# Sandwich layer: gate/up in one pass over both halves of tokens, wider scatters, tap products on GpSimd

## The diff under test

Gate/up makes one pass: each group's coefficients are used for both halves at once (four tiles a group), so `coef` keeps four groups instead of 34, and `gmm`, `gzp`, `gzs` exist per half. A buffer of `gact` holds 128 rows of both halves; a scatter writes 2 KB rows to one `act_d`, always 128 of them (short groups are filled up with spare places). There are still four buffers, now twice as large, and three of `gsil`. Taps and powers come in one load, and their product moves from VectorE to GpSimd; copies of moments and features are shared between ScalarE and VectorE. The first constants are loaded ahead of the residual of the attention part. In the down part the first half's rows are read after the last scatter, and six of the eight groups' coefficients are built between the moments of the zones; the other two stay between the matmuls of groups 2 and 4. The last four token blocks are turned by halves of the model dimension, each half behind its own two loads.

```diff
+    spare = AREA
     for g, rows in enumerate(gate["rows"]):
-        n = (len(rows) + 1) // 2
-        g_idx[:n, 2 * g] = down["where"][rows[:n]]
-        g_idx[:len(rows) - n, 2 * g + 1] = down["where"][rows[n:]]
+        places = np.concatenate([down["where"][rows], spare + np.arange(256 - len(rows))])
+        spare += 256 - len(rows)
+        g_idx[:, 2 * g:2 * g + 2] = places.reshape(2, 128).T
...
-    return np.stack([np.repeat(cp[t], 4, axis=1) for cp in (gate_cp, up_cp)], axis=2).reshape(NGG, 80, 512)
+    taps = [np.repeat(cp[t], 4, axis=1) for cp in (gate_cp, up_cp)]
+    return np.ascontiguousarray(np.concatenate(taps + [_consts()["g_pow"]], axis=2))
...
-    act_d = [nc.dram_tensor(f"act_d{g}", [AREA, 512], BF16) for g in range(2)]
+    act_d = nc.dram_tensor("act_d", [AREA + 512, 1024], BF16)
...
+                    y.dma_start(out=gmom[:, :], in_=g_mom_d[:, :]).then_inc(gm_ld, 16)
+                    y.dma_start(out=gtp[0][0:80, :], in_=g_tp_d[0, :, :]).then_inc(gt_ld[0], 16)
+                    for i in range(2):
+                        y.dma_start(out=gsup[i][:, :], in_=g_sup_d[i, :, :]).then_inc(gs_ld[i], 16)
+                    for i in range(4):
+                        y.dma_start(out=gmat[i][:, :], in_=g_mat_d[i, :, :]).then_inc(gb_ld[i], 16)
...
+            def fillers(g, k):
+
+                if k % 2 == 0 and g + 1 < NGG:
+                    return [("ft", k // 2, g + 1)]
+                return [("sc", tg, z) for z in range(1, NZ) for tg in range(2)
+                        if k == 3 and g == FIRSTS[z] - 3 + tg]
...
+                    out += [("mom", tg, z) for z in range(NZ)] + [("sc", tg, 0), ("ft", tg, 0)]
+                for g in range(NGG):
+                    for k in range(4):
+                        out += fillers(g, k)
...
             UNIT = unit_numbers()
-            BY_ACT = [u[0] == "ft" or (u[0] in ("dmom", "dsc") and u[2] % 2 == 0) for u in UNIT]
+            BY_ACT = [(u[0] == "ft" and (u[1] == 0 or u[2] % 3 != 2)) or
+                      (u[0] in ("mom", "dmom", "dsc") and u[2] % 2 == 0) for u in UNIT]
...
+            def early_weights(z):
+
+                return z if z < 6 else None
...
+                        if g + 4 < NGG:
+                            group_mats(g + 4)
+                        if g + 1 in FIRSTS[1:NZ - 1]:
+                            super_mats(FIRSTS.index(g + 1) + 1)
+                        if g == 12:
                             down_weights(0)
+                            down_weights(1)
+                        if g == 14:
                             down_taps(0)
-                    for g in range(NGG):
-                        if g + 4 < NGG:
-                            group_mats(NGG + g + 4)
-                        if g + 3 in FIRSTS[1:-1]:
-                            super_mats(NZ + FIRSTS.index(g + 3) + 1)
-                        if g == 2:
-                            for j in range(4):
-                                y.wait_ge(scat[j], 16 * (2 * NGG // 4))
-                            edge_rows(0)
-                        if 2 <= g < 18 and g % 2 == 0:
-                            zone_rows(0, (g - 2) // 2)
-                    y.wait_ge(b_mm, 4 * 2 * NGG)
-                    down_mask(0)
-                    down_mask(1)
-                    down_weights(1)
-                    down_taps(1)
-                    down_trans(1)
+                            down_taps(1)
+                        if g == 16:
+                            down_mask(0)
+                            down_mask(1)
+                        if g in (18, 20):
+                            down_trans((g - 18) // 2)
+                        if 22 <= g < 30 and g % 2 == 0:
+                            k = (g - 22) // 2
+                            y.dma_start(out=dmom[:, k * 2048:(k + 1) * 2048],
+                                        in_=d_mom_d[:, k * 2048:(k + 1) * 2048]).then_inc(dm_ld, 16)
                     for j in range(4):
-                        y.wait_ge(scat[j], 16 * NGG)
+                        y.wait_ge(scat[j], 16 * NGG // 2)
+                    for z in range(8):
+                        zone_rows(0, z)
+                        if z == 0:
+                            down_taps(2)
+                            down_weights(2)
+                            down_mask(2)
+                        if z in (2, 3, 4):
+                            down_taps(z + 1)
+                            down_weights(z + 1)
+                            down_mask(z + 1)
+                    edge_rows(0)
                     edge_rows(1)
+                    for g in (6, 7):
+                        down_taps(g)
+                        down_weights(g)
+                        down_mask(g)
                     for g in range(NDG):
-                        if g + 2 < NDG:
-                            down_taps(g + 2)
-                            down_weights(g + 2)
                         down_trans(g + 2)
-                        if g + 2 < NDG:
-                            down_mask(g + 2)
                         y.wait_ge(raw_mm, g + 1)
                         zone_rows(1, g)
...
+                    def tap_products(g):
+                        p.wait_ge(gt_ld[g % 3], 16 * (g // 3 + 1))
+                        if g >= 2:
+                            p.wait_ge(c_mm, g - 1)
+                        p.tensor_tensor(gtd[g % 2][0:80, :].rearrange("p (m r) -> p m r", m=2),
+                                        gtp[g % 3][0:80, 0:512].rearrange("p (m r) -> p m r", m=2),
+                                        AP(gtp[g % 3], 512, [[768, 80], [0, 2], [1, 256]]),
+                                        ALU.mult).then_inc(td_ev, 1)
+
+                    def scatter(r):
+                        p.wait_ge(a_ev, 2 * r + 2)
+                        p.indirect_dma_start(out=act_d[:, :],
+                                             out_offset=bass.IndirectOffsetOnAxis(ap=idx[:, r:r + 1], axis=0),
+                                             in_=at[:, r % 4 * 1024:r % 4 * 1024 + 1024], in_offset=None
+                                             ).then_inc(scat[r % 4], 16)
...
+                    tap_products(0)
+                    tap_products(1)
+                    for g in range(NGG):
+                        scatter(2 * g)
+                        if g + 2 < NGG:
+                            tap_products(g + 2)
+                        scatter(2 * g + 1)
+                        if g in (24, 26):
+                            down_products((g - 24) // 2)
+                    for g in range(2, NDG):
+                        down_products(g)
...
+                    def combine(g, rt, tg):
+                        n = 4 * g + 2 * rt + tg
                         if rt == 0:
                             copied(t, UNIT[("ft", tg, g)])
+                        if n % 4 == 0:
                             t.wait_ge(r_ev, g + 1)
                         if n >= 2:
                             t.wait_ge(s_ev, n - 1)
                         for w, acc in ((0, pg[n % 2]), (1, pu[n % 2])):
                             if w == 1 and n >= 2:
                                 t.wait_ge(a_ev, n - 1)
-                            c0 = g * 512 + w * 256 + rt * sizes(g)[0]
-                            t.matmul(acc[0:m, :], coef[:, c0:c0 + m], zs[(tg * NGG + g) % 3][:, :],
+                            c0 = g % 4 * 512 + w * 256 + rt * 128
+                            t.matmul(acc[:, :], coef[:, c0:c0 + 128], zs[tg][:, g % 3 * 512:g % 3 * 512 + 512],
                                      start=True, stop=True).then_inc(b_mm, 1)
 
...
+                    for z in range(NZ):
+                        moments(1, z)
+                    zone_sum(1, 0)
+                    features(1, 0)
+                    for g in range(NGG):
+                        for k in range(4):
+                            combine(g, k // 2, k % 2)
+                            for u in fillers(g, k):
+                                unit(u)
+                            if k == 1 and g + 2 < NGG:
+                                weights(g + 2)
+
                     for tg in range(2):
-                        for g in range(NGG):
...
+                        for z in range(8):
+                            if tg == 0 and early_weights(z) is not None:
+                                for j in range(3):
+                                    down_weights(early_weights(z), j)
+                            down_moments(tg, 2 * z)
+                            down_moments(tg, 2 * z + 1)
+                            if tg == 0 and early_weights(z) is not None:
+                                for j in range(3, 6):
+                                    down_weights(early_weights(z), j)
                         for g in range(NDG):
                             cell_sums(tg, g, 0)
                             cell_sums(tg, g, 1)
                             for q in range(9):
```

(186 more changed lines are left out.)

238 lines of the change are left out of this document (84 added, 154 removed).

## The computation

```python
x: [4, 2048, 2048] f32
h = layernorm(x)
qkv = h @ w_qkv.T + b_qkv                       # 16 heads of 128, causal softmax attention
x = x + layernorm(attention(qkv) @ w_out.T + b_out)
h = layernorm(x)

# FFN: 2048 -> 8192 -> 2048; each weight matrix is a cubic (Catmull-Rom) spline through
# 130156 control points, sampled at out*in evenly spaced places t:
i, f = floor(t), t - floor(t)
w = 0.5 * (2*p1 + (p2-p0)*f + (2*p0-5*p1+4*p2-p3)*f**2 + (3*p1-p0-3*p2+p3)*f**3)  # p0..p3 = cp[i-1..i+2]
inter = silu(h @ gate_w.T) * (h @ up_w.T)
x = x + layernorm(inter @ down_w.T)

```

## Where the time went without the edit

| what | value |
|---|---|
| time, median of 3 runs | 1644.64 us (1643.29 to 1655.38) |
| profiled execution, its time | 1642.2 us |
| its span on the slowest core (core 1) | 1640.7 us |
| spans of the 8 cores | 1630.6 to 1640.7 us |
| busy: PE / DVE / ACT / POOL | 1339.1 / 657.0 / 673.6 / 292.2 us |
| DMA | 177.92 MB, mean 108 GB/s |

### Its profile

The page is one execution under the profiler, slowest core; times in us unless marked ns, Lnnn a source line. Parts: engine busy times, 40 slices in busy tenths (PEclk is TensorE's granted clock), DMA queues, the critical chain, the costliest instruction groups (busy, mean ns, idle before and its releaser), DMA issues. The chain is left out here.

```text
span 1640.7 us, 25130 instructions; the slowest of 8 cores (1630.6 to 1640.7 us)
## 1 busy us (share of the span) xinstructions
PE 1339.1 (82%) x8080; PEld 679.0 (41%) x8080; DVE 657.0 (40%) x1126; ACT 673.6 (41%) x875; POOL 292.2 (18%) x221
## 2 busy tenths in 40 slices
PE   2799999999999999998997898376576567788981
PEld 1455555555555555555554443132222223333431
DVE  2643333333333333344443555265363333322334
ACT  1664444444444444355552334254344433222222
POOL 0000000000000000000000222155455664121232
PEclk9999999999999999999997999588788878999995
DMA  8624101231103211017154243366756634575484
GB/s 188 223 107 78 27 8 20 39 65 27 26 2 62 43 27 26 2 26 122 34 81 117 87 129 102 97 192 167 216 141 198 193 100 130 198 244 191 152 291 160
DMA packets 87702, 177.92 MB, mean 108 GB/s; under 512 B 21612, under 2 KB 63384, under 8 KB 78364
## 3 DMA queue, kind: packets, MB, share of 16 engines
q1 hardware_dynamic: 59836, 121.59, 23.5%
q0 software_dynamic: 27744, 54.73, 17.4%
HBM read 171.90 MB, written 37.75 MB: 128 GB/s over the span
## 5 line engine op out<-in xcount | busy, mean ns | idle before, releaser
L546 PE MATMUL pq<-x2T,wqk 128*128 128x512 bf16 x1536 | 362.0, 379 | 0.0
L865 DVE TENSOR_REDUCE nmax<-pscore 128x1 f32<-128x256 f32 (+7 forms) x128 | 173.6, 1356 | 223.4 <-PE pscore L741 223.1
L546 PE MATMUL pq<-wvsb,x2T 128*128 128x512 bf16 x1024 | 244.6, 382 | 0.0
L831 ACT COPY probsT<-ptrans 128x1024 bf16<-128x1024 bf16 (+3 forms) x128 | 109.1, 852 | 237.1 <-PE ptrans L747 235.5
L1347 POOL DMA_INDIRECT act_d<-gact,idxsb x136 | 173.6, 1276 | 168.6 <-DVE gact L1761 141.2
L546 PEld LDWEIGHTS pq<-x2T,wqk 128*128 128x128 bf16 x1536 | 142.3, 98 | 136.3
L840 ACT ACTIVATE probs<-pscore,nmax 128x256 bf16<-128x256 f32 (+7 forms) x128 | 156.3, 1221 | 39.7 <-PE ptrans L747 22.7
L546 PEld LDWEIGHTS pq<-wvsb,x2T 128*128 128x128 bf16 x1024 | 96.0, 99 | 94.4 <-issue 3.5
L1476 PE MATMUL pu<-gzs,coef 128*123 128x512 bf16 (+9 forms) x136 | 63.7, 468 | 87.2 <-DVE gact L1761 86.9
L1761 DVE TENSOR_TENSOR gact<-gsil,pu 123x512 bf16<-123x512 bf16 (+9 forms) x136 | 92.0, 683 | 105.8 <-DMA act_d<-gact,idxsb 75.6
L1640 ACT ACTIVATE gsil<-pg 123x512 bf16<-123x512 f32 (+9 forms) x136 | 81.5, 600 | 100.2 <-DVE gact L1761 77.8
(11 more groups left out here) (135 smaller groups left out, 1615.7 us busy)
## 6 DMA issues: line engine op xcount, KB each, us to landing
xt<-x_row SPq DMA_DIRECT2D x16, 1024.0 KB, 6.1
wqk<-wqk POOLq DMA_DIRECT2D x16, 1024.0 KB, 10.3
act<-act_d SPq DMA_DIRECT2D x32, 384.0 KB
dtr<-d_tr SPq DMA_DIRECT2D x16, 608.0 KB, 7.9
wvsb<-wv POOLq DMA_DIRECT2D x4, 2048.0 KB, 16.0
xtD<-x_row SPq DMA_DIRECT2D x8, 1024.0 KB, 8.9
xmid<-xtD SPq DMA_DIRECT2D x8, 1024.0 KB, 6.0
dlr<-d_lr SPq DMA_DIRECT2D x8, 768.0 KB, 9.3
```

The costliest lines, as they stand in the source:

```text
L546: mm = t.matmul(pq[n % 2][:, :], lhs, rhs, start=(hc == 0), stop=(hc == 15))
L831: s.copy(PT[n % 2][:, 0:w], pt[:, 0:w]).then_inc(t1_ev, 1)
L865: v.tensor_reduce(nm[:, n % 2:n % 2 + 1], ps[:, 0:w], op=ALU.max, axis=AX.X, negate=True).then_inc(mx_ev, 1)
```

## Expected

Gate/up was taken to be limited by scatters and their buffers; 110 saved there, 35 given back in the down part and 3 saved on the last rows make 78 us less: 1566 us, 8 times in 10 between 1530 and 1605.

## Timing with the edit

Change in run time: +7.3%.

The kernel takes 1764.64 us after the change (median of 4 runs, 1764.4 to 1765.47) against 1643.97 us before (median of 4 runs, 1640.87 to 1655.38): a ratio of 1.0728, with a 95% interval of 1.0681 to 1.0775. It is slower by about 121 us, where 78 us less was forecast. The profiled execution's slowest core (core 0) has a span of 1763.8 us; over the cores the spans are 1754.3 to 1763.8 us.

The account below looks back on a forecast made before the run.

Parts of the forecast that it names:

- The limit before, scatters and their four buffers: Gate/up before the change: products wait until the scatter of four tiles earlier has landed; 306 us for 136 tiles.
- The ring's round: Gate/up before: landing, product, issue and scatter instruction make some 10 to 11 us for four tiles, about the rate seen.
- the stage's busiest steady engine: Gate/up before: VectorE, needing 0.68 us for the product of a tile, against 2.25 us taken per tile.
- whether VectorE and ScalarE would bind: Gate/up after: both busy about 4 us a group, against 5.7 us a group, so they don't bind first.
- gate/up saves about 110 us: Gate/up: four buffers hold two groups, a round takes 11.5 us, so 195 us for 34 groups instead of 306.
- a Pool multiply: Gate/up after: one item in the 11.5 us round, beside 8 us landing, two products and the issue.
- The part given back in the down stage: Down stage: exposed last landing and first read, plus six groups' weights in the moments, give back about 35 us.
- The moments with the weights among them: Down stage: six groups' weights, six steps each, 2 us apart, stand in the moments stage; moments some 80 us.
- the eight groups: Down stage: eight groups of 8 us and two sets of weights, another 80 us after the moments.
- The front of the stage: Before gate/up's first group: both halves' moments cost a few microseconds more; constants loaded earlier give back 8 of 25 us.
- The last rows turned by halves: The last rows, turned by halves, save about 3 us.
- The rival named: 2 KB scatters land twice as slowly, rows read back expose another 30 us: about 1690 us; slower given 0.02.

## Afterwards

### Why the prediction was wrong

The forecast was 1566 us, between 1530 and 1605 us; 1764.64 us was measured, slower and not faster. The main cause is the place of one instruction in GpSimd's queue. The tap product for group g+2, 1.27 us long, stands behind a scatter that must wait for VectorE's products of group g, while PE may not go on to the second half of group g before it has done the weights of g+2 from that product. All engines so ran in one ring, 11.1 us a group. With the product one group earlier in the same queue, and nothing else changed, the kernel took 1558.93 us; it is the mended variant of the points below.

- **The limit before, scatters and their four buffers, was read rightly for one half of the stage only.** VectorE's products sat idle 75.6 us until a scatter of four tiles earlier had landed, but only 10.0 us of that in the first pass (1066 to 1228 us). There VectorE sat idle 53.5 us in front of the tap product itself, for a load of powers. This is the tap product of 1066 to 1228 us (busy us, mean ns; idle before):

```profile
...
L1734 DVE TENSOR_TENSOR gtd<-gtap,gpow 80x512 bf16<-80x512 f32 x31 | 21.3, 686 | 56.6 <-DMA gpow<-g_pow 53.5 <-remote 3.1
...
```

and this the product's wait for scatters over the whole span (us in total, times, longest):

```profile
...
DVE gact L1761 <- DMA act_d<-gact,idxsb: 75.6, 39, 4.5
...
```

So this constants' product was in the way of the main stream before the change too, in VectorE's queue behind a load. The products' wait for scatters is gone in the changed kernel and, but for 9.0 us, in the mended variant; the wait for the load is gone as well (1.8 us in the changed kernel). No run separates the two gains. The ring's round was put at 10 to 11 us for four tiles, about the rate seen; the rate seen, 306 us for 136 tiles, is 9.0 us for four. VectorE was also called the stage's busiest steady engine: of 306 us it was busy 139.6, PE 195.1 and GpSimd 172.8 us. The prediction tested whether VectorE and ScalarE would bind, and the edge that failed runs between the other two.

- **The step that failed: gate/up saves about 110 us, since one round of the ring of buffers takes 11.5 us for two groups, with "a Pool multiply" in it.** The multiply was entered as time to add, 1.3 us, and not as an instruction with a place in a queue, behind a wait that its reader on PE was needed to end. Gate/up, first to last product, did not fall from 304.3 us but rose to 377.2 us. PE's idle time before the weights was 162.9 us, in a stage where GpSimd is busy for 108.4 of 373 us. As long as the product stood on VectorE, it was issued for group g+3, a group earlier relative to PE's need. With the two instructions exchanged, the product ahead of one scatter, the kernel took 1642.03 us, 122.6 us less; with GpSimd's queue as it is and PE's weights matmuls two tiles later, it took 1639.93 us in one run. The page "PSUM — Partial Sum Buffer" of the Trainium skill says, under "Engine vs sequencer instructions", that the queues of ScalarE, VectorE and GpSimd are strict FIFO. The trace agrees: in each round the product starts within 0.1 us of the end of the scatter ahead of it, and PE waited for it 33 times.
- **The loss feeds on itself through the clock.** With PE idle for about 5 us in every 11, its granted clock in the stage is 0.73 to 0.74, and its matmuls' busy time in it is 208.1 us; in the mended variant the clock is 0.99 and the busy time of the stage 147.4 us. There the wait for the product is 155.9 us shorter and PE's busy time 60.7 us shorter, together more than the 205.7 us that came back; some went to other waits. The clock was no cause of its own: it rose when only the order was changed.
- **The product being slower on GpSimd is not the main reason.** It takes 1.27 us there and 0.69 us on VectorE; as long as the ring is closed the difference, 0.58 us in each of 34 rounds, makes 20 us as an estimate. The page "GPSIMD Engine Reference" of the Trainium skill, section "3.1 Elementwise — side-by-side cycle accounting", has an add of two tensors about 2 times slower there than on VectorE; the trace agrees roughly, at 1.8 times for this multiply. But with the product back on VectorE, a group ahead, the kernel took 1556.76 and 1557.26 us, within 2 us of the mended GpSimd variant.
- **The part given back in the down stage, about 35 us, was right in kind and too small.** It measured 43.9 us. The moments with the weights among them were put at 80 us and took 100.3 us (last product to first cell sums, 1450.4 to 1550.7 us), at a granted clock of 0.62; the eight groups were put at 80 us and took 77. With the weights of groups 1 to 7 put back between the matmuls of the group before, the kernel took 1745.64 us, 19.0 us less, and 20.1 us of the stretch went; the other 23.8 us are mostly the last scatter's landing and the reading back, which a second pass used to hide (10.2 us before the first moment and 11.7 us of waits for rows after it).
- **The front of the stage** was to cost a few microseconds and give back 8; the first product starts 5.5 us later than before.
- **The last rows turned by halves, 3 us forecast, gave nothing that shows:** from the last down moment to the end it is 120.5 us against 119.7 us before. No run isolates that part.
- **The rival named, that scatters of 2 KB rows would land twice as slowly, did not come true.** Nothing waits for them in the changed kernel, and in the mended one they land in 6.0 us by the median, where the sum had 8. Its other half, rows read back that expose 30 us, came in part: the 10.2 and 11.7 us above.
- **That the mended variant comes within 7 us of the forecast is in part luck.** A group was estimated at 5.7 us and takes 5.1 us, but not by the ring of four buffers: that ring was to set the pace, and VectorE's products wait for scatters only 9.0 us in 173 us. Against the kernel before, whose profiled span is 80.6 us longer, gate/up saves 131.3 us and not 110, the first product comes 5.1 us later, the down stretch gives back 43.4 us and not 35, and the end loses 2.2 us instead of saving 3. The errors cancel. The sum had no term for the order, and the order was worth 205.7 us.

### What to carry to other kernels

When an instruction moves to another engine, write down what stands ahead of it in that engine's queue and what the reader of its result must do first for that to finish. If this closes a ring, each pass through it costs every latency of the ring once; here 11.1 us a group with no engine near its limit, and an engine that is busy for 29% of the stage can be the one that sets the time. Work of an independent stream (here constants' products) belongs a whole iteration ahead of waits on the main stream: one group more was worth 205.7 us, half a group only 122.6 us. The sign of the ring here was a stage in which every engine and DMA became less busy while the time grew. In a ring every edge shows a long wait, and the longest is not the one to cut: GpSimd waited 283.8 us for VectorE, ScalarE 174.6 us for PE, VectorE 168.7 us for ScalarE, and PE 162.9 us for GpSimd. The edge to cut is the one whose awaited instruction needs nothing of the main stream, here PE's wait for the tap product.

### What was not expected of the hardware

- GpSimd's time for a scatter instruction depends on the number of rows; that rows of 2 KB instead of 1 KB cost it more does not show. Those of 128 rows of 2 KB take 0.97 to 1.08 us in the changed kernel, and those of 128 rows of 1 KB took 0.97 us by the median in the kernel before, to `act_d` as to `y_d`. The mean of 1.28 us of the scatters to `act_d` before comes from its short groups, and it does not simply rise with the rows: by the median 1.65 us for 118 rows, 1.09 for 119, 1.00 for 120, 1.67 for 122, 1.40 for 123, 1.32 for 124. Scatters always of 128 rows, and half as many, brought the engine's time for them from 173.6 to 67.4 us. Why single counts are dear is not shown.
- How much the clock adds to a ring: with PE idle for about 5 us in every group of 11 us, its granted clock is 0.73 to 0.74 in the changed kernel's stage, and a matmul `pg` takes 0.53 us by the mean. In the mended variant, with the stage in 174 us instead of 373 us, the clock is 0.99 and the same matmul takes 0.38 us.
